# Gathering ahead on GpSimd, first pattern rows in 16 blocks, and layer 2 first on ScalarE and GpSimd

## What was changed

GpSimd issues 18 gathers a step instead of 16 in its first eight steps, until it is 16 rows ahead, and 16 a step from then on. Within a step it makes the layer 2 product of step s ahead of the layer 1 product of s+1. ScalarE does `keep_s` of layer 2 right behind `keep_x` of layer 2; `keep_s` of layer 1 moves behind the `x0t` copy and `show_x`. The pattern rows of step 0 come in 16 blocks of 8 rows, six from SyncE's queue between the two halves of `rep_a` and ten from ScalarE's; those of step 1 go to `x_sb[2]`, which is not yet in use, so that those of step 2 wait only for the pattern rows of step 0 to be used.

```diff
+def gathers_issued(s):
+    return min(M * TILES, M // 2 * (s + 6) + max(0, min(M // 2, 2 * (s + 1))))
+SINGLE_BLOCKS = tuple((g, i, i + 1, int(i >= g)) for g in range(P // QUAD) for i in range(QUAD // FB))
+FIRST_ON_SP = 6
+        partner_sb = [x_sb[2] if s == 1 else partner for s in range(STEPS)]
+        partner_total = [16 * (len(SINGLE_BLOCKS) + len(PARTNER_BLOCKS) * s) for s in range(STEPS)]
 ...
             def load_partner(s):
                 sp.wait_ge(rows_stored[s % 2], 16 * ROWS_DMAS * (s // 2 + 1))
-                if s > 0:
-                    sp.wait_ge(partner_shown, s)
-                    sp.wait_ge(squared, s)
+                sp.wait_ge(partner_shown, 1 if s == 2 else s)
+                sp.wait_ge(squared, 1 if s == 2 else s)
 ...
             store_rows(0)
-            load_partner(0)
-            for g in range(len(GROUPS)):
-                load_a(0, g)
+            sp.wait_ge(rows_stored[0], 16 * ROWS_DMAS)
+            load_a(0, 0)
+            for g, lo, hi, shift in SINGLE_BLOCKS[0:FIRST_ON_SP]:
+                sp.dma_start(partner[QUAD * g + FB * lo:QUAD * g + FB * hi, :, :].rearrange("p c n -> p (c n)"),
+                             partner_rows(0, lo, hi, shift)).then_inc(partner_in, 16)
+            load_a(0, 1)
             store_rows(1)
 ...
+            def gather_until(s):
+                done, until = (gathers_issued(at) for at in (s - 1, s))
+                for n in range(done, until):
+                    gather(n // M, (n % M,))
 ...
             products(1, 0)
             gather_half(4)
-            for s in range(STEPS):
+            products(1, 1)
+            products(2, 0)
+            gather_until(0)
+            for s in range(1, STEPS):
+                products(2, s)
                 if s + 1 < STEPS:
                     products(1, s + 1)
-                products(2, s)
-                gather_half(s + 5)
+                gather_until(s)
 ...
             def keep_x(layer, s):
+                if layer == 2 and s == 0:
+                    act.wait_ge(partner_shown, 2)
+                    act.wait_ge(squared, 2)
 ...
-            for g, lo, hi, shift in PARTNER_BLOCKS[0:FIRST_ON_ACT]:
+            for g, lo, hi, shift in SINGLE_BLOCKS[FIRST_ON_SP:]:
                 act.dma_start(partner[QUAD * g + FB * lo:QUAD * g + FB * hi, :, :].rearrange("p c n -> p (c n)"),
                               partner_rows(0, lo, hi, shift)).then_inc(partner_in, 16)
             show_partner(0)
             square(0)
             act.wait_ge(rows_stored[1], 16 * ROWS_DMAS)
-            act.wait_ge(partner_shown, 1)
-            act.wait_ge(squared, 1)
             for g, lo, hi, shift in PARTNER_BLOCKS:
-                act.dma_start(partner[QUAD * g + FB * lo:QUAD * g + FB * hi, :, :].rearrange("p c n -> p (c n)"),
+                act.dma_start(x_sb[2][QUAD * g + FB * lo:QUAD * g + FB * hi, :, :].rearrange("p c n -> p (c n)"),
                               partner_rows(1, lo, hi, shift)).then_inc(partner_in, 16)
 ...
                 if s < STEPS:
                     keep_x(2, s)
+                    keep_s(2, s)
                 if s + 1 < STEPS:
                     keep_x(1, s + 1)
-                    keep_s(1, s + 1)
                 if s in TURN:
-                    take_x0t(TURN[s])
+                    take_x0t(TURN[s][0])
                 if s + 1 < STEPS:
                     show_x(1, s + 1, (2, s - 1))
+                    keep_s(1, s + 1)
                 if s < STEPS:
-                    keep_s(2, s)
                     keep_relu01(1, s)
```

More of the change, by code:

```diff
@@ L36 @@
 X_SLOTS = 4
-TR_SLOT = {1: 5, 2: 0}
-TURN = {0: 1, 2: 2, **{s: (s + 3) // 2 for s in range(3, STEPS - 4, 2)}}
+TURN = {0: (1, 5), 2: (2, 0), **{s: ((s + 3) // 2, 0) for s in range(3, STEPS - 4, 2)}}
 IDS = 4
-FIRST_ON_ACT = 4
 F1, F2 = 512, 256
@@ L195, in store_rows @@
                     at = s - DRAM_STEPS
-                    sp.wait_ge(partner_in, 16 * len(PARTNER_BLOCKS) * (at + 1))
+                    sp.wait_ge(partner_in, partner_total[at])
                     for g in range(len(GROUPS)):
@@ L226, in load_partner @@
                 sp.wait_ge(rows_stored[s % 2], 16 * ROWS_DMAS * (s // 2 + 1))
-                if s > 0:
-                    sp.wait_ge(partner_shown, s)
-                    sp.wait_ge(squared, s)
-                for g, lo, hi, shift in PARTNER_BLOCKS if s > 0 else PARTNER_BLOCKS[FIRST_ON_ACT:]:
+                sp.wait_ge(partner_shown, 1 if s == 2 else s)
+                sp.wait_ge(squared, 1 if s == 2 else s)
+                for g, lo, hi, shift in PARTNER_BLOCKS:
                     sp.dma_start(partner[QUAD * g + FB * lo:QUAD * g + FB * hi, :, :]
@@ L277, in _ @@
                 if s in TURN:
-                    store_rows(2 * TURN[s])
-                    store_rows(2 * TURN[s] + 1)
+                    for half in range(2):
+                        store_rows(2 * TURN[s][0] + half)
                 if s < 3:
@@ L457, in take_bank, with layer_of @@
                 return acc[n % 2]
-            def layer_of(layer, s, turn=None, after=None):
+            def layer_of(layer, s, turn=(None, None), after=None):
                 bank = take_bank(layer, s)
@@ L468, in layer_of @@
                 for k, (of, t, width) in enumerate(SLOTS[layer]):
-                    if turn is not None and k == TR_SLOT[layer]:
-                        transpose(turn, after)
+                    if k == turn[1]:
+                        transpose(turn[0], after)
                     if layer and k == POOL_SLOT[layer]:
@@ L495, in _ @@
                 if s < STEPS:
-                    layer_of(1, s, TURN[0] if s == 0 else None, 0)
+                    layer_of(1, s, TURN[0] if s == 0 else (None, None), 0)
                 if 1 <= s < STEPS - 1:
@@ L499, in _ @@
                 if s >= 1:
-                    layer_of(2, s - 1, TURN.get(s), s + 1)
+                    layer_of(2, s - 1, TURN.get(s, (None, None)), s + 1)
             pe.wait_ge(mlp_in, 16 * 3)
@@ L545, in show_partner @@
             def show_partner(s):
-                act.wait_ge(partner_in, 16 * len(PARTNER_BLOCKS) * (s + 1))
+                act.wait_ge(partner_in, partner_total[s])
                 if s != 1:
@@ L551, in show_partner @@
                     act.wait_ge(slot_full, slots_end(0, 0 if s == 2 else s - 1))
-                nc.scalar.activation(partner_ps[s][:, :, :], partner[:, :, :], ACT.Copy).then_inc(partner_shown, 1)
+                nc.scalar.activation(partner_ps[s][:, :, :], partner_sb[s][:, :, :], ACT.Copy).then_inc(partner_shown, 1)
             def square(s):
-                act.wait_ge(partner_in, 16 * len(PARTNER_BLOCKS) * (s + 1))
+                act.wait_ge(partner_in, partner_total[s])
                 if s >= 1:
                     act.wait_ge(slot_used, FIRST_SLOT[0, s - 1] + 1)
-                nc.scalar.activation(squares[:, :, :], partner[0:M, :, :], ACT.Square).then_inc(squared, 1)
+                nc.scalar.activation(squares[:, :, :], partner_sb[s][0:M, :, :], ACT.Square).then_inc(squared, 1)
             def keep_x(layer, s):
```

## What the kernel has to compute

```python
e = jnp.stack([tbl_0[ids[:, 0]], ..., tbl_31[ids[:, 31]]], axis=1)      # (2048, 32, 16)
x0 = xk = e
for W in (W0, W1, W2):                                                  # (32, hk_1, 64)
    xk = jax.nn.relu(jnp.einsum('bmd,bhd,mhk->bkd', x0, xk, W))         # (2048, 64, 16)
    outs.append(jnp.sum(xk, axis=2))
h = jnp.concatenate([jnp.concatenate(outs, axis=1), dense_ctx], axis=1)
h = jnp.maximum(h @ W_top1 + b_top1, 0.0)
h = jnp.maximum(h @ W_top2 + b_top2, 0.0)
y = h @ W_top3                                                          # (2048, 1)
```

## The kernel as it stood

| what | value |
|---|---|
| time, median of three | 1428.89 us |
| profiled execution: time, span | 1424.78 us, 1422.8 us |
| granted TensorE clock, mean | 0.947 |
| PE busy | 1164.0 us (82%) |
| DVE busy | 1110.4 us (78%) |
| ACT busy | 842.6 us (59%) |
| POOL busy | 917.1 us (64%) |
| gathers, L324 on POOL, x512 | 484.6 us busy, mean 946 ns, idle before 152.7 us |
| layer 2 product on POOL, L345, x32 | mean 8946 ns |
| layer 1 product on POOL, L345, x32 | mean 4552 ns |
| products on DVE, L384, 128x2048 | mean 2283 ns |
| wait of the transposes, L437 on PE, 300 to 1300 us | 100.3 us in 12 waits, longest 9.4 us |

### Its profile

One profiled execution on the slowest core, in us unless ns is written; L12 is line 12 of the kernel. 1 busy time (PEld: TensorE's weight loads), 2 busy tenths in 40 slices (PEclk: granted clock), 3 DMA queues, 4 the chain that ended last, 5 costly groups with the idle time before them and its releaser, 6 DMA issues.

```text
span 1422.8 us, 13872 instructions
## 1 busy us (share of the span) xinstructions
PE 1164.0 (82%) x5008; PEld 368.9 (26%) x5008; DVE 1110.4 (78%) x505; ACT 842.6 (59%) x877; POOL 917.1 (64%) x582
## 2 busy tenths in 40 slices
PE   0038979879889797979889797979799797999998
PEld 0002223222222222222222222322222222222233
DVE  0037969888969796989969796979979796999820
ACT  0026766565757675665757675665757675777432
POOL 7728886786777777686777767676876767233300
PEclk9969989989989998999999898999989998999999
DMA  2454343425353433425353433424353433433100
GB/s 45 112 194 108 141 112 110 169 107 171 137 169 139 151 142 81 153 96 168 137 170 139 155 140 87 165 86 158 138 169 138 158 140 105 168 138 108 48 6 0
DMA packets 86156, 179.77 MB, mean 126 GB/s; under 512 B 17892, under 2 KB 64740, under 8 KB 69688
## 3 DMA queue, kind: packets, MB, share of 16 engines
q1 hardware_dynamic: 69449, 173.82, 34.1%
q0 software_dynamic: 16384, 4.23, 3.0%
q10 hardware_dynamic: 255, 0.85, 0.2%
HBM read 159.43 MB, written 19.41 MB: 126 GB/s over the span
## 4 chain that ended last, share of the span: by engine, by line
DVE 27%; PE 24%; issue 22%; DMA 16%; SPq 4%; POOL 3%; ACT 3%; ACTq 0%; DVEq 0%; POOLq 0%
DVE slot L384 25%; PE acc L444 18%; DMA rep_b<-rows_dram 13%; POOL emb L324 3%; SPq L203 3%; DMA partner<-rows_dram 3%; PE tr L437 2%; ACT s_sb L585 1%; DVE z L401 1%; PE s_ps L523 1%; DVE z L394 1%; SPq L221 1%; SPq L206 1%; POOL pool_prod L345 1%; ACT x0t L542 1%
## 5 line engine op out<-in xcount | busy, mean ns | idle before, releaser
L444 PE MATMUL acc<-slot,w_sb 128*64 128x512 f32 x3840 | 872.4, 600 | 54.9 <-DVE slot L384 54.6
L324 POOL DMA_INDIRECT emb<-in_tbl,ids_sb x512 | 484.6, 946 | 152.7 <-issue 147.1
L444 PEld LDWEIGHTS acc<-slot,w_sb 128*64 128x64 f32 x3840 | 261.9, 137 | 657.7 <-issue 435.1
L345 POOL TENSOR_TENSOR pool_prod<-s_sb,rep_b 128x4096 f32<-128x4096 f32 x32 | 286.3, 8946 | 88.5 <-ACT s_sb L585 88.5
L384 DVE TENSOR_TENSOR slot<-s_ps,rep_a 128x2048 f32<-128x2048 f32 x98 | 221.0, 2284 | 151.9 <-PE acc L444 125.0
L384 DVE TENSOR_TENSOR slot<-x_ps,rep_b 128x2048 f32<-128x2048 f32 x128 | 287.0, 2283 | 18.8 <-issue 13.4
L384 DVE TENSOR_TENSOR slot<-x_ps,rep_a 128x2048 f32<-128x2048 f32 x128 | 286.8, 2283 | 6.4 <-ACT x_ps L594 6.4
L585 ACT ACTIVATE s_sb<-x_sb 32x1024 f32<-32x1024 f32 x256 | 270.1, 1055 | 4.0
L345 POOL TENSOR_TENSOR pool_prod<-s_sb,rep_a 128x2048 f32<-128x2048 f32 x32 | 145.7, 4552 | 185.1 <-issue 92.6
L573 ACT ACTIVATE x_sb<-acc 64x512 f32<-64x512 f32 x256 | 151.4, 591 | 99.8 <-PE acc L444 97.5
L444 PE MATMUL acc<-pool_prod,w_sb 128*64 128x512 f32 x768 | 191.2, 636 | 6.7 <-POOL pool_prod L345 6.7
(11 more groups left out here) (41 smaller groups left out, 238.5 us busy)
## 6 DMA issues: line engine op xcount, KB each, us to landing
rep_a<-rows_dram SPq DMA_DIRECT2D x64, 1024.0 KB, 8.6
rep_b<-rows_dram SPq DMA_DIRECT2D x64, 1024.0 KB, 6.6
rows_dram<-x0t SPq DMA_DIRECT2D x128, 128.0 KB
emb<-in_tbl,ids_sb POOLq DMA_INDIRECT x512
partner<-rows_dram SPq DMA_DIRECT2D x61, 96.0 KB
partner<-rows_dram SPq DMA_DIRECT2D x61, 64.0 KB
partner<-rows_dram SPq DMA_DIRECT2D x30, 128.0 KB
partner<-rows_dram SPq DMA_DIRECT2D x61, 32.0 KB
```

Of the source, the lines that this page charges most:

```text
L324: nc.gpsimd.indirect_dma_start(emb[i % 2][:, m, :], None, tables[m][:, :], bass.IndirectOffsetOnAxis(ap=ids_sb[:, i % IDS, m:m + 1], axis= ...
L345: nc.gpsimd.tensor_tensor(pool_prod[layer][:, :, :, :], s_sb[layer][:, :, :].unsqueeze(2).broadcast_to([P, 2, n, CH]), rep_tiles(s, t, n), ...
L444: last = nc.tensor.matmul(bank[H * c:H * c + H, :], weight, moving[:, c, :], start=start, stop=stop)
```

## On the chip

Faster: a run takes 5.8% less time than it did.

The changed kernel takes 1345.38 us (median of four runs, 1344.9 to 1346.18), where the kernel before took 1428.36 us in the same comparison: a ratio of 0.9418, 95% interval 0.9402 to 0.9435, 83 us faster. The forecast of 1383 us with a range of 1358 to 1412 us had the direction right and the gain too small.

What follows compares the result with a forecast made beforehand. The prediction took turns, steps where TensorE transposes a gathered tile, to stretch the VectorE and TensorE pipeline, with x0t copy, row stores and rep_b load behind. Sum: 1428.9 - 50 + 8 - 4 = 1383 us, range 1358 to 1412.

Steps and rivals of the forecast that it cites:

- The wait for the gathers ends: Before the transposes of a gathered tile: TensorE's waits, 100.3 us in 12 turns, go from the second or third turn on.
- The x0t copy done 6.2 us after TensorE got to the transposes: In a turn's new ScalarE order: x0t copy done at about 634.3 us where it was 638.4.
- The stores and rep_b follow as before, so a turn gains about 4.2 us: Behind the x0t copy: row stores and rep_b load unchanged, gain 4.2 us a turn, not 7.4; twelve turns 50 us.
- That the row stores and rep_b would bound a turn after the change: In a turn: the chain behind the transposes (x0t copy, row stores, rep_b load) stays, limiting the gain to about 4.2 us.
- VectorE's own work of about 72 us in two steps: In the main loop: VectorE needs about 72 us of two steps' 79.5 us, so it allows the forecast gain.
- 8 us lost in step 2, 4 us gained at the start: TensorE waits about 8 us once for GpSimd's later layer 1 product; first pattern rows may land 4 us sooner.
- The way to slower, a layer 1 product late in every step: GpSimd's layer 1 product 2 us late in each of 30 steps, costing 60 us, 1443 us; slower given 0.11.

## Review

### Why the prediction had the direction right and the gain too small

**The main cause of the outcome.** The change takes away a wait of TensorE of 8.4 us before the transposes of each of 12 turns, and puts the x0t copy ahead of a keep_s, so that the row stores and the load of rep_b behind it come sooner. VectorE had stood in these turns for slots that TensorE released late; its waits from 300 to 1220 us fall from 123.4 to 36.9 us. The 18 gathers a step alone, on the kernel before, bring it from 1428.1 to 1368.4 us; everything but them brings it to 1372.6 us; together 1345.4 us. With the lead, ScalarE's order and the new start but GpSimd's old order it is 1334.9 us. So the gain is that of the lead and of ScalarE's order, with 4.6 us from the start, and GpSimd's order takes about 10 us back.

**The wait for the gathers ends: right.** Before, TensorE waited 100.3 us for them in 12 turns; after, the transposes start as soon as TensorE gets to them.

**The x0t copy done 6.2 us after TensorE got to the transposes: right.** Measured 5.7 us (603.95 to 609.63).

**"The stores and rep_b follow as before, so a turn gains about 4.2 us": this step failed.** The term 12 x 4.2 = 50 us measured 82.6 us, 6.9 us for each of the twelve intervals from tile 3 to tile 15. The forecast took rep_b to be what VectorE goes on with in a turn of the kernel before. There it was not: in each of the twelve turns VectorE had waited 8.5 to 12.3 us for product slots that TensorE released late, and in none did it wait ahead of the new rep_b, which was in before it got that far. Issuing rep_b ahead of the row stores in the kernel before left the turn as it was where the gathers were not disturbed: a wait for slots of 9.07 us and the first rep_b product 31.13 us behind the layer 0 products, against 9.06 and 31.13 us; that kernel as a whole got slower, 1448.3 us.

The slots were late for two reasons. In the turn traced TensorE had stood 7.40 us, and it then worked at a lower clock. The granted clock was 1.00 of full speed from 624 to 628 us, ahead of the wait, fell while TensorE stood, was 0.50 (the lower of its two levels, 1.2 GHz) through the transposes, from 635.45 to 637.28 us, and was 1.00 again from 641 to 647 us; in the same stretch of a turn after the change (603.95 to 609.50 us) it was 1.00. The transposes took 1.90 us before and 1.09 us after, the next 16 matmuls 4.67 and 3.65 us, 1.8 us together. The Trainium skill, "TensorE: Matmul & The Clock Gate", section "What's actually happening", calls the slow state the default, which activity releases; the trace agrees, with a clock that fell in the wait and rose under the matmuls behind it.

So a turn's end moved from the slots to rep_b. In the turn traced, VectorE's first rep_b product comes 6.1 us sooner, counted from its layer 0 products, of which the earlier x0t copy is 4.7 us and the rest is time that rep_b had in hand before. This is also one of the milder turns: TensorE's waits alternate between 7.4 and 9.3 us, and the forecast worked its 4.2 us from one of 7.4 us. In the mean of the twelve turns the x0t copy comes 5.7 us sooner (18.1 us behind the layer 0 products before, 12.4 after), and VectorE's waits are 7.2 us less in each. The 4.2 us left out both the longer turns and the time in hand.

**That the row stores and rep_b would bound a turn after the change: right.** Loading rep_b and rep_a ahead of the stores in the changed kernel takes VectorE's 3.0 us wait away and gives 1302.3 us. A pair of steps goes from 72.6 to 69.4 us.

**VectorE's own work of about 72 us in two steps: too high.** It fits the mean duration of 2.283 us for 30 products and the sums. Products in a row follow each other every 2.20 us, which makes 69.3 us with the sums (30 x 2.20 + 2.2 + 1.1), and the changed kernel with the loads ahead of the stores takes 69.4. Here it changed no term, since the forecast pair of steps lay above it.

**8 us lost in step 2, 4 us gained at the start: right.** The turn of tile 2 came 9.3 us later relative to that of tile 1, with TensorE waiting 9.40 us for GpSimd's layer 1 product; the first x0t copy after the start came 4.6 us sooner.

**The way to slower, a layer 1 product late in every step: it did not come about.** After step 2, TensorE has no wait for a product of GpSimd from 300 to 1223 us. It does come about, once in two steps (12 waits, 48.6 us), when ScalarE keeps its old order under GpSimd's new one: 1454.4 us.

**The sum.** By the traces the spans differ by 79.1 us (1422.8 to 1343.7; the execution traced before the change was a quicker one, 1424.8 us): 4.6 gained at the start, 9.3 lost in step 2, 82.6 gained in the turns, and 1.3 in the end part, rounded. The range was too narrow on the fast side by 13 us, because the size of a turn's gain had been taken as known.

### What to carry to other kernels

When a wait ends in several places at once, ask which of them ends last before the change and which after: a chain that lands just in time does not bound anything yet, and taking its length as the floor undersizes the gain. Test it by moving that chain alone, in both kernels; here the same edit, loads ahead of stores, cost 20 us before the change and brought 43 us after it. And an order of one engine must be read with that of the engine that feeds it: in the changed kernel, putting ScalarE's old order back alone gave 1454.4 us, as GpSimd then waited for it, and putting GpSimd's old order back alone gave 1334.9 us, faster than with both new.

### What the runs showed of the hardware that was not expected

- With the load of rep_b (two issues of 1 MB) started about 0.6 us ahead of a tile's last gather, the transposes began 6.3 to 6.5 us after that gather's issue, in six turns of the kernel before with the loads ahead of the stores; started 1.6 us behind it, in the six turns between, they began 2.4 to 2.6 us after. Which part of this the queues and which the memory makes was not tried.
- VectorE's 128x2048 products last 2.28 us each but start every 2.20 us when nothing holds them (597.75, 602.15 for two at a time), so mean durations overstate a full VectorE by some 4%.
- A wait of 7.40 us cost TensorE another 1.8 us in slower matmuls behind it, at a granted clock of 0.50 through the transposes and 1.00 after the change.
